# A convolution with a low-rank part on eight cores: two low-rank products move into the first unit, idle products stand on both sides of the norm, and ScalarE's list has another order

## Chip, cores and metric

One Trainium2 chip, eight cores, one image of the batch on each; the filter goes to all of them. The metric is the device time of the slowest core, in microseconds (us).

## What is computed

The reference adds to x a 3x3 convolution (stride 1, padding 1, 256 channels in and out) of the group-normalised x, with a filter that has a low-rank part:

```python
def _L0_conv_ref(x, W0, lora_A, lora_B):        # x (8, 256, 80, 80) float32
    base_out = _conv(x, W0)                      # W0 (256, 256, 3, 3)
    low = _conv(x, lora_A.reshape(8, 256, 3, 3))
    delta = jnp.einsum('or,brhw->bohw', lora_B, low)
    return base_out + 2.0 * delta
# _gn(v): (v - mean) / sqrt(var + 1e-5) over each group of 8 channels x 80 x 80
x = x + _L0_conv_ref(_gn(x), W0, lora_A, lora_B)
```

## The kernel before

The low-rank part is folded into the filter. TensorE multiplies lora_A by lora_B in ten float32 products (`DELTA_ORDER`, L1103), one for each channel block c and pair of taps m; each has its bank of PSUM (`DELTA_BANK`). VectorE adds each to the filter in SBUF (`merge(n)`, L693, in the order of `MERGE_ORDER`, counted by the semaphore `merged`). Products 0 to 5 come first, then two group sums for the statistics of channel block 0 (L1089), then products 6 to 9; 8 and 9 reuse banks and wait for merges 1 and 2.

The convolution goes by four output rows at a time through six points (a Winograd-like transform along the rows, none along the columns). The work comes in six units, each a pair of points of one half of the image. Activations and filter are split into a high and a low float16 part, so that there is a product high x high, one high x low and one low x high. A unit has 72 products of 400 columns on TensorE for each of the two channel blocks (L1121). The first two units, both with the pair `ENDS`, run interleaved: `FRONT` = (1,0), (0,0), (0,1), (1,1), as (unit, channel block). ScalarE saves the results of (1,0) at its end (`save_part`, L552), since (0,0) needs the same banks. In (1,0) the order is, for tile group 0: high x high (12 products), high x low (12), low x high (12); then the same for group 1. The first product into a bank waits until the low-rank product there has been merged (`merged`).

The scale of the filter's float16 parts comes from a norm: ScalarE squares the low-rank factors and the four parts of the filter (`w_square_sum(c, part)`, L476, each behind its transfer, L340) and sums them along the row; TensorE sums across the partitions (the norm, L1108, once `squares_ready` is at six); VectorE makes a power of two of it (`take_w_scale`, L823 to L839). Then ScalarE rounds the middle tap of the first filter part (L606), its other two taps (L609), and the other parts (`round_w`, L501); VectorE makes the low parts (`lo_w`, L845). Behind the norm TensorE runs eight products of zeros, 256 columns each, into an unused bank (L1113); another sixteen stand at the kernel's start.

Activations: ScalarE and VectorE take the statistics (`take_stats`, two quarters of each block, two passes over a quarter, the second with the first one's mean; `take_pieces`) and centre x in place (`centre`, L489 and L817). VectorE makes the transform (`start_transform`, `end_transform`, L869 and L887), ScalarE rounds to the high part (`round_first_hi`, L541; `round_hi`, L534), VectorE makes the low part (`round_lo`, L908). The statistics of block 1 write their unused outputs over the low-rank factors' SBUF, so ScalarE waits for all ten low-rank products ahead of them (`delta_ready`).

Everything is written out by hand: each engine works its list in program order, and semaphores tie the engines together. ScalarE's list around the change: statistics of block 0, a centring of 1600 elements, the root of the variance, squares of block 0 (two), the first rounding of (1,0), squares of block 1 (two), the second rounding, a centring of 1760, the filter's roundings, and so on.

Of the kernel before, what the change touches and what calls it, by code (L numbers as in the profile page):

```python
# [17 lines left out]
ACT = mybir.ActivationFunctionType  # L18
# [7 lines left out]
P = 128  # L26
# [7 lines left out]
NORM_BANK, NORM_COL = 0, CH  # L34


DELTA_ORDER = ((0, 0), (0, 1), (0, 3), (0, 4), (0, 2), (1, 0), (1, 1), (1, 2), (1, 3), (1, 4))
DELTA_BANK = (2, 4, 6, 0, 3, 5, 7, 1, 2, 4)
SUMS_BEHIND = 6
MERGE_ORDER = ((0, 0), (0, 1), (0, 3), (1, 3), (1, 4), (0, 4), (0, 2), (1, 0), (1, 1), (1, 2))  # L40

WARM_BANK, WARM_PRODUCTS, WARM_COLS = 6, 8, 256
# [48 lines left out]
FOLDED = 2 * NC  # L91
# [17 lines left out]
CENTRE_PARTS = (((1, 22), (22, 42)), ((0, 22), (22, 41), (0, 11), (11, 22)))  # L109

ACT_CENTRES = {(1, 0, 1): 1, (0, 0, 0): 2, (0, 0, 1): 3, (0, 1, 0): 4, (0, 1, 1): 5, (1, 1, None): 7}
# [15 lines left out]
def build(nc, x, w0t, lora_t, out):  # L127
# [3 lines left out]
    with ExitStack() as ctx:  # L131
# [320 lines left out]
        def _(act):  # L452
# [38 lines left out]
            def round_w(n):  # L491
                if n < FOLDED:

                    act.wait_ge(merged, (2, 6, 9, 5)[n])
# [97 lines left out]
            centre(0, 0, 1)  # L592
            take_root(0)
            for part in range(2):
                w_square_sum(0, part)
            act.wait_ge(scale_ready, 1)
            round_first_hi(1, 0, 0)
            for part in range(2):
                w_square_sum(1, part)
            round_first_hi(1, 0, 1)  # L600
            centre(1, 0, 0)
# [8 lines left out]
            round_w(1)  # L610
            round_hi(1, 0, 1)
            nc.scalar.activation(evac_scale[:], evac_table[:], ACT.Identity, scale=w_power[:]).then_inc(evac_ready, 1)
            centre(1, 0, 1)
# [7 lines left out]
            def amid_stats():  # L621
                for n in range(PRODS):
                    save_part(n)
                round_hi(0, 0, 1)

            take_stats(1, 1, amid_stats)
# [8 lines left out]
            centre(0, 1, 1)  # L635
# [40 lines left out]
        def _(dve):  # L676
# [301 lines left out]
            end_transform(1, 0, 0, 1)  # L978
            merge(3)
            merge(4)  # L980
            take_w_scale()
            merge(5)
            start_transform(1, 0, 1)
            end_transform(1, 0, 1)
            round_lo(1, 0, 0)
            for n in range(2):
                lo_w(n)
# [6 lines left out]
            round_lo(0, 0, 0)  # L994
            take_pieces(1, range(4, len(DVE_PIECES[1])))
            for n in range(2, FOLDED):
                lo_w(n)
# [80 lines left out]
        def _(pe):  # L1078
# [13 lines left out]
            for n, (c, m) in enumerate(DELTA_ORDER):  # L1092
                rows, cols = (2 * RANK, 2 * CH) if m < MERGES - 1 else (RANK, CH)
                if n == SUMS_BEHIND:
# [4 lines left out]
                if n >= 8:  # L1099

                    pe.wait_ge(merged, n - 7)
# [127 lines left out]
```

## Time and profile before

| | us |
|---|---|
| median of 3 runs (185.74 to 186.47) | 186.38 |
| profiled execution, device time | 185.7 |
| its span on the slowest core, core 5 | 183.5 |
| spans of the eight cores | 182.0 to 183.5 |
| TensorE busy (share of the span) | 171.8 (94%) |
| VectorE busy | 155.1 (85%) |
| ScalarE busy | 95.5 (52%) |
| GpSimd busy | 18.4 (10%) |

The profile is that of one execution; the rows below are of core 5 unless they name another. PE is TensorE's matmul, PEld its weight load, DVE VectorE, ACT ScalarE, POOL GpSimd, SP the engine that issues the loads and stores. The granted clock is given as a share of 2.4 GHz, so 0.50 is 1.2 GHz. The records of the even cores show 1.00 throughout, though their products last as long as those of the odd cores do where these show 0.50; clocks are therefore read from odd cores.

### The profile page before, as it was taken

What the parts mean: (1) busy time and instruction counts of PE and PEld (TensorE: products, weight loads), DVE (VectorE), ACT (ScalarE), POOL (GpSimd) and SP (SyncE); (2) the same over time, 40 slices, a digit from 0 to 9 for tenths busy, and PEclk for the clock granted to TensorE, in tenths of its full rate; (3) what the DMA queues carried; (4) which work ended last, traced back from release to release, by engine and by line L of the source; (5) the groups of instructions that cost most, each with busy time, mean ns of one, the idle gap of its engine ahead of it and who ended that gap; (6) DMA issues with size and microseconds to landing.
All of it is one profiled execution on the core that took longest, in us unless ns stands there. A gap on an engine that the chain in (4) does not pass through costs nothing.

```text
span 183.5 us, 2374 instructions; the slowest of 8 cores (182.0 to 183.5 us)
## 1 busy us (share of the span) xinstructions
PE 171.8 (94%) x932; PEld 96.9 (53%) x932; DVE 155.1 (85%) x200; ACT 95.5 (52%) x103; POOL 18.4 (10%) x54
## 2 busy tenths in 40 slices
PE   7199899999999999999999999999999999999980
PEld 4133444554555555555555555555555555555570
DVE  3045699999989999989999999998699993988982
ACT  3496898989869759926895196210821022000000
POOL 5000001100200500303060007000000000000000
PEclk9955555999999999999999999999999999999999
DMA  5999998000090394095479803990000098000826
GB/s 170 228 304 322 319 333 287 20 2 0 0 167 8 60 196 88 7 173 103 78 97 159 105 0 53 162 145 2 0 0 0 4 405 310 0 4 0 357 84 274
DMA packets 9514, 23.04 MB, mean 126 GB/s; under 512 B 520, under 2 KB 5648, under 8 KB 9104
## 3 DMA queue, kind: packets, MB, share of 16 engines
q0 software_dynamic: 6576, 7.28, 26.2%
q1 hardware_dynamic: 2928, 15.62, 25.2%
q8 instruction: 7, 0.11, 0.2%
q14 instruction: 3, 0.02, 0.0%
HBM read 9.07 MB, written 6.55 MB: 85 GB/s over the span
## 4 chain that ended last, share of the span: by engine, by line
PE 87%; DMA 4%; DVE 3%; ACT 2%; issue 1%; SPq 0%; POOL 0%; DVEq 0%; POOLq 0%
PE ps L1121 78%; PE ps L1103 9%; DMA prod<-lora_dram 4%; DVE xs L1074 2%; ACT prod L552 2%; PE ps L1089 1%; PE ps L1108 0%; POOL prod L388 0%; ACT w_hi L606 0%; SPq L355 0%; DVEq L131 0%; SPq L356 0%; DVE lora_bound L827 0%; DVE w_inverse L837 0%; DVE w_bound L831 0%
## 5 line engine op out<-in xcount | busy, mean ns | idle before, releaser
L1121 PE MATMUL ps<-u,w_hi 128*128 128x395 f16 (+3 forms) x588 | 104.4, 333 | 0.5 <-ACT w_hi L606 0.3
L1121 PEld LDWEIGHTS ps<-u,w_hi 128*128 128x128 f16 x588 | 57.4, 99 | 43.2 <-issue 1.5
L1121 PE MATMUL ps<-u,w_lo 128*128 128x395 f16 (+3 forms) x294 | 53.6, 329 | 0.0
L1121 PEld LDWEIGHTS ps<-u,w_lo 128*128 128x128 f16 x294 | 28.6, 98 | 20.2
L908 DVE SCALAR_TENSOR_TENSOR u<-t_rows,row_scale,u 128x1600 f16<-128x1600 f32 (+1 forms) x15 | 22.9, 1546 | 3.4 <-ACT u L534 2.5
L580 ACT ACTIVATE prod<-ps,bias,evac_scale 128x800 f32<-128x800 f32 x12 | 11.8, 1014 | 25.4 <-PE ps L1121 25.4
L534 ACT ACTIVATE u<-t_rows,row_scale 128x1600 f16<-128x1600 f32 (+1 forms) x13 | 18.4, 1421 | 3.6 <-DVE t_rows L887 1.8
L1103 PE MATMUL ps<-prod 16*128 16x512 f32 (+1 forms) x20 | 16.2, 994 | 4.0 <-DMA prod<-lora_dram 4.0
L719 DVE BATCH_NORM_STATS2 stats<-xs 128x6 f32<-128x400 f32 x16 | 8.1, 564 | 9.8 <-DMA xs<-x_dram 9.8
L869 DVE SCALAR_TENSOR_TENSOR common<-xs 128x1600 f32<-128x1600 f32 (+2 forms) x13 | 15.3, 1178 | 0.2 <-ACT xs L489 0.2
L1103 PEld LDWEIGHTS ps<-prod 16*128 16x128 f32 (+1 forms) x20 | 6.1, 325 | 12.2 <-issue 5.7
L489 ACT ACTIVATE xs<-xs,neg_mean 128x1600 f32<-128x1600 f32 (+4 forms) x7 | 10.7, 1542 | 3.2 <-DVE neg_mean L758 2.3
L578 ACT ACTIVATE prod<-ps,evac_scale 128x800 f32<-128x800 f32 x4 | 3.7, 922 | 14.4 <-PE ps L1121 14.4
L934 DVE SCALAR_TENSOR_TENSOR xs<-prod,xs 128x800 f32<-128x800 f32 x12 | 11.1, 983 | 0.0
L966 DVE TENSOR_TENSOR xs<-prod,xs 128x1600 f32<-128x1600 f32 x6 | 10.7, 1818 | 0.1
L1074 DVE SCALAR_TENSOR_TENSOR xs<-ps,evac_scale,xs 128x400 f32<-128x400 f32 (+2 forms) x20 | 9.4, 542 | 0.8 <-PE ps L1121 0.8
L1064 DVE SCALAR_TENSOR_TENSOR xs<-ps,evac_scale,xs 128x800 f32<-128x800 f32 x8 | 7.9, 1045 | 1.6 <-PE ps L1121 1.5
L442 POOL DMA_DIRECT2D common<-xs x4 | 6.8, 1832 | 21.5 <-ACT common L519 21.5
L894 DVE SCALAR_TENSOR_TENSOR t_rows<-common 128x800 f32<-128x800 f32 x8 | 7.9, 987 | 0.8 <-DMA common<-xs 0.7
L887 DVE SCALAR_TENSOR_TENSOR t_rows<-xs,common 128x400 f32<-128x400 f32 (+2 forms) x9 | 8.1, 897 | 0.3
L897 DVE SCALAR_TENSOR_TENSOR t_rows<-common 128x800 f32<-128x800 f32 x8 | 7.9, 982 | 0.0
L845 DVE SCALAR_TENSOR_TENSOR w_lo<-w_full,w_scale,w_hi 128x768 f16<-128x768 f32 x8 | 7.7, 1008 | 0.0
(102 smaller groups left out, 124.1 us busy)
## 6 DMA issues: line engine op xcount, KB each, us to landing
xs<-x_dram SPq DMA_DIRECT2D x6, 800.0 KB, 14.2
out_dram<-xs SPq DMA_DIRECT2D x3, 1600.0 KB, 6.0
common<-xs POOLq DMA_DIRECT2D x4, 800.0 KB, 10.3
xs<-x_dram SPq DMA_DIRECT2D x4, 400.0 KB, 17.3
prod<-spare POOLq DMA_DIRECT2D x4, 400.0 KB, 4.8
w_full<-w0t_dram SPq DMA_DIRECT2D x2, 768.0 KB, 15.1
prod<-spare POOLq DMA_DIRECT2D x2, 768.0 KB, 8.0
out_dram<-xs SPq DMA_DIRECT2D x1, 800.0 KB, 3.6
```

Of the source, the lines that this page charges most:

```text
L489: nc.scalar.activation(rows, rows, ACT.Identity, bias=neg_mean[:, c:c + 1]).then_inc(act_centred, 1)
L534: nc.scalar.activation(flat(u[:, s % 2, c, 0, tiles_of(g)]), flat(t_rows[:, c, tiles_of(g)]), ACT.Identity, scale=row_scale[:, c:c + 1]).t ...
L580: nc.scalar.activation(dst, src, ACT.Identity, scale=evac_scale[:, j:j + 1], bias=bias[:, SHARE_OF[j], co:co + 1]).then_inc(prod_ready, 1)
L719: nc.vector.bn_stats(stats[:, c, at:at + 2, :].rearrange("p n k -> p (n k)"), quarter(c, q)[:, piece * PIECE:(piece + 1) * PIECE]).then_in ...
L869: nc.vector.scalar_tensor_tensor(out=both_points(common[:, c, tiles], k), in0=two_rows(half, c, near, tiles, k), scalar=scalar, in1=two_ro ...
L887: nc.vector.scalar_tensor_tensor(out=both_points(t_rows[:, c, tiles], k), in0=two_rows(half, c, 0, tiles, k), scalar=A2 * B2, in1=both_poi ...
L908: nc.vector.scalar_tensor_tensor(out=flat(u[:, s % 2, c, 1, tiles_of(g)]), in0=flat(t_rows[:, c, tiles_of(g)]), scalar=row_scale[:, c:c + ...
L934: nc.vector.scalar_tensor_tensor(out=y, in0=plane(part[:, co, :]), scalar=scalar, in1=y, op0=ALU.mult, op1=ALU.add).then_inc(y_done, 1)
L966: nc.vector.tensor_tensor(y, part.rearrange("p c (t w) -> p c t w", w=W), y, ALU.add).then_inc(y_done, 1)
L1074: nc.vector.scalar_tensor_tensor(out=y, in0=src, scalar=evac_scale[:, at + row:at + row + 1], in1=y, op0=ALU.mult, op1=ALU.add).then_inc(y ...
L1103: nc.tensor.matmul(ps[:, DELTA_BANK[n], 0:cols], lora[0:rows, at:at + P], lora_bb[0:rows, 0:cols], start=True, stop=True).then_inc(delta_r ...
L1121: return nc.tensor.matmul(plane(ps[:, bank_of(k, co) + bank, 0:(t1 - t0) * W])[:, :, o0:o1], w[:, ci, UNITS[s][1][k], kw, co * P:(co + 1) ...
```

## The change

TensorE: the low-rank products are put in another order, and the last two of them, now (1,1) and (1,2) with 512 columns each, are issued inside the first unit, behind the twelve high x high and behind the twelve high x low products of group 0. They wait for merges 5 and 6, which free their banks. Nine idle products stand ahead of the norm, eight still behind it. The waits of the unit's first products on merges follow the new order.

ScalarE: the squares of block 0 stand ahead of all centring, with the root of the variance between them; the first squares of block 1 stand ahead of the first rounding of (1,0), the second ones behind it. The centring of 1600 elements is cut into two of 800, one behind the squares and one behind the filter's first roundings; the other centrings follow there. The statistics of block 1's second quarter are no longer split around the saving of (1,0)'s results but stand behind it.

VectorE: `take_w_scale` stands ahead of merges 3 to 5 instead of amid them; the low part of (1,0) and the filter's low parts 0 and 1 come ahead of the transform of group 1; the low parts 2 and 3 are spread between the statistics' pieces.

```diff
@@ -34,12 +34,15 @@
 NORM_BANK, NORM_COL = 0, CH
-DELTA_ORDER = ((0, 0), (0, 1), (0, 3), (0, 4), (0, 2), (1, 0), (1, 1), (1, 2), (1, 3), (1, 4))
-DELTA_BANK = (2, 4, 6, 0, 3, 5, 7, 1, 2, 4)
+DELTA_ORDER = ((0, 0), (0, 1), (0, 3), (0, 4), (0, 2), (1, 3), (1, 4), (1, 0), (1, 1), (1, 2))
+DELTA_BANK = (2, 4, 6, 0, 3, 5, 7, 1, 5, 7)
 SUMS_BEHIND = 6
-MERGE_ORDER = ((0, 0), (0, 1), (0, 3), (1, 3), (1, 4), (0, 4), (0, 2), (1, 0), (1, 1), (1, 2))
-WARM_BANK, WARM_PRODUCTS, WARM_COLS = 6, 8, 256
+MERGE_ORDER = ((0, 0), (0, 1), (0, 3), (0, 4), (1, 3), (1, 4), (0, 2), (1, 0), (1, 1), (1, 2))
+EARLY_DELTAS = 8
+WARM_BANK, WARM_COLS = 6, 256
+WARM_PRODUCTS = (9, 8)
 EARLY_BANK, EARLY_PRODUCTS = 7, 16
 W_PARTS = ((0, 6), (6, 9))
 TILE_ROWS = 4
@@ -106,9 +109,9 @@
-CENTRE_PARTS = (((1, 22), (22, 42)), ((0, 22), (22, 41), (0, 11), (11, 22)))
-ACT_CENTRES = {(1, 0, 1): 1, (0, 0, 0): 2, (0, 0, 1): 3, (0, 1, 0): 4, (0, 1, 1): 5, (1, 1, None): 7}
+CENTRE_PARTS = (((1, 22), (22, 32), (32, 42), (22, 42)), ((0, 22), (22, 41), (0, 11), (11, 22)))
+ACT_CENTRES = {(1, 0, 1): 2, (0, 0, 0): 3, (0, 0, 1): 4, (0, 1, 0): 5, (0, 1, 1): 6, (1, 1, None): 8}
 PRODS = 2 * NC
 PRODUCTS = [(k, co) for k in range(2) for co in range(NC)]
 LAST_PRODUCTS = [(k, co) for co in range(NC) for k in range(2)]
@@ -491,7 +494,7 @@
             def round_w(n):
                 if n < FOLDED:
-                    act.wait_ge(merged, (2, 6, 9, 5)[n])
+                    act.wait_ge(merged, (2, 4, 9, 6)[n])
                 else:
                     if n < FOLDED + 2 * NC:
@@ -589,16 +592,15 @@
             lora_square_sum(0, 0, TAPS * TAPS)
             lora_square_sum(1, TAPS * TAPS, TAPS * TAPS + 1)
             take_stats(0, 1)
-            centre(0, 0, 1)
+            w_square_sum(0, 0)
             take_root(0)
-            for part in range(2):
-                w_square_sum(0, part)
+            w_square_sum(0, 1)
+            w_square_sum(1, 0)
             act.wait_ge(scale_ready, 1)
             round_first_hi(1, 0, 0)
-            for part in range(2):
-                w_square_sum(1, part)
+            w_square_sum(1, 1)
             round_first_hi(1, 0, 1)
-            centre(1, 0, 0)
+            centre(0, 0, 1)
             act.wait_ge(w_scale_ready, 1)
             act.wait_ge(merged, 2)
@@ -608,9 +610,11 @@
             others = [w.rearrange("p (t n) -> p t n", t=TAPS)[:, 0:TAPS:2] for w in (w_part(w_hi, 0), g_tile(0))]
             nc.scalar.activation(others[0], others[1], ACT.Identity, scale=w_scale[:]).then_inc(whi_ready, 1)
             round_w(1)
+            centre(0, 0, 2)
+            nc.scalar.activation(evac_scale[:], evac_table[:], ACT.Identity, scale=w_power[:]).then_inc(evac_ready, 1)
+            centre(1, 0, 0)
+            centre(1, 0, 1)
             round_hi(1, 0, 1)
-            nc.scalar.activation(evac_scale[:], evac_table[:], ACT.Identity, scale=w_power[:]).then_inc(evac_ready, 1)
-            centre(1, 0, 1)
             act.wait_ge(delta_ready, NC * MERGES)
             take_stats(1, 0)
             round_w(2)
@@ -618,12 +622,10 @@
             round_hi(0, 0, 0)
             act.wait_ge(evac_ready, 1)
-            def amid_stats():
-                for n in range(PRODS):
-                    save_part(n)
-                round_hi(0, 0, 1)
-            take_stats(1, 1, amid_stats)
+            for n in range(PRODS):
+                save_part(n)
+            round_hi(0, 0, 1)
+            take_stats(1, 1)
             scale_even()
             centre(1, 1, 3)
             take_root(1)
@@ -632,7 +634,7 @@
             for k in range(2):
                 round_first_hi(0, 1, k)
             centre(0, 1, 0)
-            centre(0, 1, 1)
+            centre(0, 1, 3)
             round_hi(0, 1, 1)
             scale_odd()
             for c in range(NC):
@@ -976,15 +978,15 @@
                 merge(n)
             start_transform(1, 0, 0, 1)
             end_transform(1, 0, 0, 1)
+            take_w_scale()
             merge(3)
+            round_lo(1, 0, 0)
             merge(4)
-            take_w_scale()
             merge(5)
+            for n in range(2):
+                lo_w(n)
             start_transform(1, 0, 1)
             end_transform(1, 0, 1)
-            round_lo(1, 0, 0)
-            for n in range(2):
-                lo_w(n)
             for n in range(6, NC * MERGES):
                 merge(n)
             round_lo(1, 0, 1)
@@ -992,9 +994,9 @@
                 transform(0, 0, g)
             take_pieces(1, range(4))
             round_lo(0, 0, 0)
+            lo_w(2)
             take_pieces(1, range(4, len(DVE_PIECES[1])))
-            for n in range(2, FOLDED):
-                lo_w(n)
+            lo_w(3)
             round_lo(0, 0, 1)
             take_moments(1)
             take_scale(1, lambda: centre(1, 1, 2), lambda: start_transform(0, 1, 0, 0),
@@ -1089,27 +1091,35 @@
                 nc.tensor.matmul(ps[:, NORM_BANK, NORM_COL + columns.start:NORM_COL + columns.stop], group_ones[:], rows,
                                  start=True, stop=True).then_inc(sums_ready, 1)
-            for n, (c, m) in enumerate(DELTA_ORDER):
+            def delta(n):
+                (c, m), bank_free = DELTA_ORDER[n], (5, 6)
                 rows, cols = (2 * RANK, 2 * CH) if m < MERGES - 1 else (RANK, CH)
-                if n == SUMS_BEHIND:
-                    pe.wait_ge(consts_ready, CONSTS)
-                    pe.wait_ge(groups_ready, P // 32)
-                    group_sum(0, turn_in[:, 0:2], slice(0, 2))
-                    group_sum(1, dev_in[:, 0:1], slice(2, 3))
-                if n >= 8:
-                    pe.wait_ge(merged, n - 7)
+                if n >= EARLY_DELTAS:
+                    pe.wait_ge(merged, bank_free[n - EARLY_DELTAS])
                 at = 2 * m * CH + c * P
                 nc.tensor.matmul(ps[:, DELTA_BANK[n], 0:cols], lora[0:rows, at:at + P], lora_bb[0:rows, 0:cols],
                                  start=True, stop=True).then_inc(delta_ready, 1)
+            for n in range(SUMS_BEHIND):
+                delta(n)
+            pe.wait_ge(consts_ready, CONSTS)
+            pe.wait_ge(groups_ready, P // 32)
+            group_sum(0, turn_in[:, 0:2], slice(0, 2))
+            group_sum(1, dev_in[:, 0:1], slice(2, 3))
+            for n in range(SUMS_BEHIND, EARLY_DELTAS):
+                delta(n)
             pe.wait_ge(var_ready, 1)
+            for _ in range(WARM_PRODUCTS[0]):
+                nc.tensor.matmul(ps[:, NORM_BANK, NORM_COL:NORM_COL + WARM_COLS], warm[:, 0:P], warm[:, P:],
+                                 start=True, stop=True)
             pe.wait_ge(squares_ready, 2 * NC + 2)
             nc.tensor.matmul(ps[:, NORM_BANK, NORM_COL:NORM_COL + 2 * NC + 2], ones[:], squares[:],
                              start=True, stop=True).then_inc(norm2_ready, 1)
             pe.wait_ge(merged, 3)
-            for _ in range(WARM_PRODUCTS):
+            for _ in range(WARM_PRODUCTS[1]):
                 nc.tensor.matmul(ps[:, WARM_BANK, 0:WARM_COLS], warm[:, 0:P], warm[:, P:], start=True, stop=True)
             GROUPS = [(g * G_TILES, (g + 1) * G_TILES, g) for g in range(NG)]
@@ -1137,7 +1147,7 @@
                         for n, (k, co) in enumerate(PRODUCTS):
                             if s == 1 and w is w_hi and hl == 0:
-                                pe.wait_ge(merged, ((4, 5, 3, 6), (7, 8, 9, 10))[g][n])
+                                pe.wait_ge(merged, ((1, 2, 3, 4), (7, 9, 10, 8))[g][n])
                             if (s, ci) == (0, 0) and w is w_hi and hl + g == 0:
                                 pe.wait_ge(part_saved, n + 1)
@@ -1166,6 +1176,9 @@
                                              ci == (0 if s else NC - 1) and w is w_lo and kw == 2)
                             if g == NG - 1 and w is w_lo and (s, ci) != (0, 0):
                                 mm.then_inc(part_done if s else pe_done, 1)
+                        if (s, ci) == (1, 0) and w is w_hi and g == 0:
+                            delta(EARLY_DELTAS + hl)
             for k, co in PRODUCTS:
```

## Rows read from the trace of the kernel before

**Rows 1.** The page: TensorE's granted clock, in 40 slices of 4.59 us.

```profile
PEclk9955555999999999999999999999999999999999
```

**Rows 2.** Spans and mean granted clocks of cores 1 and 5.

```profile
core 1: 183.3 us, clock 0.931
core 5: 183.5 us, clock 0.932
```

**Rows 3.** Chain that ended last, in order: start us, us, what.

```profile
20.18 6.41 PE ps L1103 x8
26.59 0.54 PE ps L1108 x2
...
28.44 0.52 ACT w_hi L606
...
45.12 129.81 PE ps L1121 x765
```

**Rows 4.** TensorE's timeline: start us, us, line, operation, count, [idle before].

```profile
26.97 1.87 PE L1113 MATMUL ps<-warm 128*128 128x256 f16 x8
29.09 5.94 PE L1121 MATMUL ps<-u,w_hi 128*128 128x400 f16 x24 [0.25 <-ACT w_hi L606]
...
36.90 4.23 PE L1121 MATMUL ps<-u,w_hi 128*128 128x400 f16 x24
```

**Rows 5.** Stretches, cores 5, 1: us, PE busy, granted clock, DMA.

```profile
32.00:33.00 1.00, 1.00 (x6) 0.80 0.22 90
...
31.00:32.00 1.00, 1.00 (x5) 0.68 0.85 333
```

**Rows 6.** TensorE's timelines on core 1 (two rows) and core 7.

```profile
27.34 0.59 PE L1108 MATMUL ps<-squares,ones 128*128 128x6 f32 x2
...
29.91 5.17 PE L1121 MATMUL ps<-u,w_hi 128*128 128x400 f16 x24 [0.25 <-ACT w_hi L606]
...
27.21 0.59 PE L1108 MATMUL ps<-squares,ones 128*128 128x6 f32 x2
```

**Rows 7.** Line 1103, 22-23 us: ns min/median/max, first and last start.

```profile
L1103 PE MATMUL ps<-prod x3: 1056/1056/1056, 21.1 to 22.8; 16*128 16x512 f32 x3
```

**Rows 8.** ScalarE's timeline, core 5.

```profile
19.18 1.63 ACT L489 ACTIVATE xs<-xs,neg_mean 128x1600 f32<-128x1600 f32 x1 [2.32 <-DVE neg_mean L758]
...
23.10 0.61 ACT L541 ACTIVATE u<-t_rows,row_scale 128x400 f16<-128x400 f32 x1
23.62 1.47 ACT L476 ACTIVATE w_lo<-w_full 128x1536 bf16<-128x1536 f32 x1
...
25.82 0.18 ACT L476 ACTIVATION_READ_ACCUMULATOR w_lo<-w_full 128x1 f32 x1
...
33.23 1.52 ACT L459 ACTIVATE prod<-xs 128x1600 bf16<-128x1600 f32 x1
...
38.81 0.96 ACT L534 ACTIVATE u<-t_rows,row_scale 128x800 f16<-128x800 f32 x1 [0.56 <-DVE t_rows L887]
...
41.68 3.38 ACT L552 ACTIVATE prod<-ps,evac_scale 128x800 f32<-128x800 f32 x4 [0.39 <-PE ps L1121]
```

**Rows 9.** Transfers of filter block 1, time to landing; cores 5, 1, 7.

```profile
L340 SPq DMA_DIRECT2D w_full<-w0t_dram x2: 695/695/695, 6.6 to 7.3; - x2
...
DMA to landing us min/median/max: 16.6/16.6/16.6
...
L340 SPq DMA_DIRECT2D w_full<-w0t_dram x1: 1041/1041/1041, 6.2 to 6.2; - x1
...
DMA to landing us min/median/max: 17.7/17.7/17.7
...
L340 SPq DMA_DIRECT2D w_full<-w0t_dram x1: 669/669/669, 6.7 to 6.7; - x1
...
DMA to landing us min/median/max: 16.5/16.5/16.5
```

**Rows 10.** VectorE's timeline, core 5: merges ahead of the scale.

```profile
26.04 1.08 DVE L693 SCALAR_TENSOR_TENSOR w_full<-ps,w_full 128x512 f32<-128x512 f32 x2
```

## The prediction

> **What bounds the kernel now.** I read the digits of the granted clock first, then the spans of the cores, then the chain of waits in order of time, and last each engine around the place that the change touches.
>
> The clock row has fives from about 9 to 32 us and nines behind [rows 1]: TensorE works through the low-rank products and the start of the first unit at 1.2 GHz. The cores end close together, core 5 last at 183.5 us, core 1 at 183.3 [rows 2]. The chain [rows 3] runs over TensorE: low-rank products, the last eight instructions of them from 20.18 to 26.59, the norm until 27.13, a string of one-column steps on VectorE, ScalarE's rounding of the middle tap from 28.44, and convolution products from 29.09 on. The stretch from 45.12 is one piece of 129.81 us of products. So whatever shifts the end of the first front unit shifts the end of the kernel, if ScalarE and VectorE keep up. Two sums count: when the first product starts, and how much TensorE does from there.
>
> The clock adds a third. The first 24 products take 5.94 us, the same number later 4.23 [rows 4]. On core 5 the second from 32 to 33 us has a mean clock of 0.80, so it rose near 32.4; on core 1 the second from 31 to 32 has 0.68, so near 31.6 [rows 5]. That is 5.4 us after core 5's first idle product at 26.97. Time at 1.2 GHz behind the first product costs half of itself: (32.4 - 29.09) / 2 = 1.65 us on core 5; on core 1, whose first product starts at 29.91 [rows 6], it is 0.85.
>
> **Part 1: two products go into the first unit.** Low-rank products are float32 and come as two instructions each. Three 512-column ones in a row start at 21.1 and, last, 22.8 [rows 7]: 0.85 us each, 1.7 a product, at 1.2 GHz. The two moved ones now have 512 columns both (the 256-column one has changed place with an earlier one): 2 x 1.7 = 3.4 us at 1.2 GHz, 1.7 at 2.4 GHz, estimated with the factor of two that the clock has. In the unit nothing hides them: TensorE has no gap there. What of them runs below full speed is in the clock's term already, since that term is half of the time at 1.2 GHz whatever runs in it. Bounds: 1.7 if the pass from float16 to float32 weights is free, 2.1 if each of the four instructions waits 0.1; none of these rows has such a pass. I take 1.7, as the float32 instructions start 0.85 apart, no more than their columns take. Their waits are for merges 5 and 6, which VectorE reaches a few steps behind the filter's scale, while the twelve products ahead of the first moved one still run; queued behind such a wait would be the whole unit.
>
> **Part 2: what leaves the front.** Ahead of the norm only one 256-column and one 512-column product remain behind the group sums: 20.1 + 2 x 0.43 + 2 x 0.85 = 22.7. The nine idle products then take, at eight in 1.87 us [rows 4], some 2.0: TensorE is free at 24.7 where the norm now starts at 26.59. That is a gain of 1.9 us only if the squares are there. They are the next thing late.
>
> **Part 3: ScalarE's order.** Today ScalarE idles 2.3 us, centres (19.18), squares channel block 0, rounds the first half (23.10), squares block 1 (23.62) and has read the last accumulator at 26.00 [rows 8]. The new order puts the first part of block 1's squares ahead of that rounding. It looks like a gain of the whole centring, 1.6 us, but that square waits for its filter. The transfers of block 1, issued at 6.6 and 7.3, land 16.6 us later: at 23.2 and 23.9 [rows 9]. So ScalarE, early with block 0, stops until 23.2, with the rounding that now stands behind it. From the starts in rows 8 the square takes 23.62 to 25.09, 1.47 to the next instruction; the rounding 0.52; the second square with its accumulator 25.09 to 26.00, 0.91. New end of the squares: 23.25 + 1.47 + 0.52 + 0.91 = 26.15, against 26.00 today. The squares come no earlier; what is won is the delay of the norm behind them, 26.59 - 26.2 = 0.4 us. On core 1 the transfer is issued at 6.2 and lands at 23.9 [rows 9], which gives 26.9 against a norm at 27.34 [rows 6]: 0.4 too. On core 7 it lands at 6.7 + 16.5 = 23.2, which gives 26.2 against 27.21: 1.0.
>
> VectorE is free then, for the two merges that it does from 26.04 to 27.12 [rows 10] now stand behind the scale. They are not lost: they run amid the unit, and the low parts and transforms that follow come some 0.8 us later; the products that read them start later too, by part 1. ScalarE has its second rounding and the halved centring (half of a 1.63 us one, 0.8) done by 27.7, ahead of the scale at about 28.0. So the first product comes 0.4 earlier on cores 5 and 1, 1.0 on core 7.
>
> **Part 4: the idle products.** The eight behind the norm stay. The nine ahead of it cost nothing, as TensorE would wait for the squares until 26.2 anyway; if the squares were ready before 24.7 they would hold the norm up by what is left of them. Do they bring the clock up earlier? They last 2.0 us, and then TensorE stands idle for 1.5. Today eight idle products, a gap of a quarter of a microsecond and 3.3 us of products stand ahead of core 5's rise [rows 4, 5]; a burst of 2.0 with a longer gap behind it is less than that. I take no gain; the other bound is that the clock is up at the first product, 1.65 on core 5 and 0.85 on core 1. The Trainium skill, "TensorE: Matmul & The Clock Gate", Part 1, has it that "the default state is throttled, and activity releases the throttle". By that sentence alone the nine would help, and rival 1 has the time; the rows show that not all activity does it, as the float32 products stay at 0.50 from 9 us on.
>
> **Part 5: ScalarE behind.** Its statistics of the second block wait until all ten low-rank products are done, so they move behind the second moved one. From there to the first part that ScalarE has to save, TensorE has 12 + 24 + 3 = 39 products at 4.23 / 24 = 0.176, 6.9 us. ScalarE has the statistics, two roundings of the filter and a rounding of a tile: from 33.23 to 39.77, less a wait of 0.56, 6.0 us today [rows 8]. Cover 0.9 us. The saving itself, 3.38 us from 41.68, keeps its pace. The last quarter's statistics, whose first pass stands ahead of the saving today, move behind it whole; the second block's scale comes later by that pass, as long as the 1.52 us one at 33.23, and by the delay of the unit, which moves its users too. I price it at nothing; rival 3 has the other case.
>
> **The sum.** On cores 5 and 1: + 1.7 - 0.4 = + 1.3 us. On core 7: + 0.7. The slowest core of a run is now one, now another, since rise and landing differ, so I take + 1.2. The profiled execution took 185.7 us, a span of 183.5 and 2.2 around it; that gives 186.9. It was 0.7 below the median of the runs, 186.38. From the median: 187.6, 0.6% slower.
>
> **Rivals.**
> 1. The nine idle products count, and the clock is up when the unit starts. For it: they are the very kind that stands ahead of the rise now. Against: the gap of 1.5 us. Core 5: 1.3 - 1.65 = - 0.3; core 1: 1.3 - 0.85 = + 0.4, so 183.7 against today's 183.5 for the slowest: + 0.2, 186.6 us.
> 2. Not slower: the filter's second block has landed when ScalarE asks for it, at about 21.6. Then the squares end while the idle products run, the norm starts at 24.7, and VectorE, free at 26.0, starts the scale 1.1 us earlier than at 27.1; TensorE is dense from 22.7 and the clock up. Core 1, the least favoured: 1.7 - 1.1 - 0.85 = - 0.3, 183.0 against 183.5: - 0.5, 185.9 us. It decides at a landing 1.6 us earlier than core 5's; against it, cores 1, 5 and 7 have 23.2 to 23.9.
> 3. Slower still: the cover of part 5 is gone, or the float32 products amid the unit bring the clock down. The rows show the clock low beside such products, never what they do to a high one. A fall that lasts as long as the rise took, 3.9 to 5.4 us, would cost half of it, 2.0 to 2.7: 189.6 to 190.3; a late ScalarE alone 0.5 to 1, 188.1 to 188.6.
>
> That the change doesn't do what it says is the forecast's own case in one point: the squares move ahead in the text and not in time.
>
> **How the numbers follow.** The forecast has 0.62, its own spread + 0.7 to + 1.7 us; rival 1 0.15, rival 2 0.08, rival 3 0.15. A measurement of this kernel can tell about 0.5%, 0.93 us, from no change. Three quarters of the forecast's spread lie above that: slower 0.47 + 0.15, less a little, 0.61. Within 0.5%: the rest of the forecast, rival 1 and most of rival 2, 0.32. Faster 0.07. The range reaches from below rival 1 to a late ScalarE: 186.2 to 188.8.
>
> **What would show it.** Right: an idle stretch of ScalarE ahead of block 1's first square, ended by the filter's transfer; the norm 0.3 to 1.0 us earlier in its core than the end of the old products; an idle TensorE between the nine products and the norm; two float32 products of 0.85 us amid the first unit; the end of that unit 0.7 to 1.7 us later; the clock's rise still behind the first product. Wrong: squares complete before 25 us, a clock at 1.00 when the unit starts, or a first unit that ends no later than now.

## The result and the profile after

The changed kernel took 187.86 us (187.18 to 188.12, median of four runs), the kernel before 186.08 in the same rounds: ratio 1.0083, 95% interval 1.006 to 1.0106, slower. Forecast: 187.6, slower by 0.6%. The profiled execution took 188.12, a span of 185.8 on core 5. A few executions of some kernels below fell into a slower state of the chip; they are left out of the times and ratios.

The page's clock row (TensorE's granted clock, 40 slices) and two cores' spans:

```profile
PEclk9999999999999999999999999999999999999997
...
core 1: 185.2 us, clock 0.927
core 5: 185.8 us, clock 0.993
```

Core 5's record has no slice at half speed, where [rows 1] had one of 1.2 GHz until 32 us; its products nonetheless last as long as at 1.2 GHz (the x11 below). This time the record of core 5 is the one not to be read; core 1's falls to 0.50 and agrees with the durations. The chain that ended last, core 5 (start us, us, what):

```profile
6.72 16.74 DMA w_full<-w0t_dram
...
26.46 0.61 PE ps L1119 x2
...
29.55 3.83 PE ps L1131 x11
33.38 1.05 PE ps L1101 x2
34.42 2.14 PE ps L1131 x12
36.56 1.05 PE ps L1101 x2
37.62 6.73 PE ps L1131 x39
44.43 3.39 ACT prod L555 x4
47.87 129.81 PE ps L1131 x765
```

Where [rows 3] had low-rank products ahead of the norm, a transfer of the filter now stands: the squares wait for it. The moved products are the two rows of 1.05 us at 33.38 and 36.56. The last piece is the same 129.81 us, and starts at 47.87 instead of 45.12. Over the eight cores that piece starts at 43.84 to 45.44 before, mean 44.85, and at 46.53 to 47.87 after, mean 46.97: 2.1 us later. (The two profiled executions differ by 2.4 us, since that of before lay 0.3 below the median of these rounds and that of after 0.3 above its own; the medians differ by 1.8, and the ratio says 1.5.)

ScalarE on core 5 (start us, us, line, operation, [idle before]) shows the stop for the filter, against [rows 8]:

```profile
21.36 0.18 ACT L479 ACTIVATION_READ_ACCUMULATOR w_lo<-w_full 128x1 f32 x1
23.49 1.48 ACT L479 ACTIVATE w_lo<-w_full 128x1536 bf16<-128x1536 f32 x1 [1.94 <-DMA w_full<-w0t_dram]
...
26.22 0.19 ACT L479 ACTIVATION_READ_ACCUMULATOR w_lo<-w_full 128x1 f32 x1
...
44.43 0.93 ACT L555 ACTIVATE prod<-ps,evac_scale 128x800 f32<-128x800 f32 x1 [0.88 <-PE ps L1131]
```

It is done with block 0 at 21.5, waits 1.94 us, and the squares are complete at 26.4. At 44.43 ScalarE has waited 0.88 us for the products that it saves: the cover of part 5 held.

TensorE on core 1, and its granted clock there (us, PE busy, clock, DMA share, GB/s):

```profile
22.83 2.10 PE L1116 MATMUL ps<-warm 128*128 128x256 f16 x9
26.09 0.59 PE L1119 MATMUL ps<-squares,ones 128*128 128x6 f32 x2 [1.16 <-ACT w_lo L479]
...
28.66 3.86 PE L1131 MATMUL ps<-u,w_hi 128*128 128x400 f16 x12 [0.26 <-ACT w_hi L608]
32.45 1.12 PE L1101 MATMUL ps<-prod 16*128 16x512 f32 x2
33.51 2.21 PE L1131 MATMUL ps<-u,w_hi 128*128 128x400 f16 x12
35.65 1.12 PE L1101 MATMUL ps<-prod 16*128 16x512 f32 x2
36.70 2.21 PE L1131 MATMUL ps<-u,w_lo 128*128 128x400 f16 x12
38.74 4.23 PE L1131 MATMUL ps<-u,w_hi 128*128 128x400 f16 x24
```

```profile
31.00:32.00 1.00, 1.00 (x5) 0.56 0.61 243
32.00:33.00 1.00, 1.00 (x6) 1.00 0.24 98
```

The first product comes at 28.66 where [rows 6] had 29.91, but the clock rises at 31.9 instead of 31.6 [rows 5]. So time at 1.2 GHz behind the first product grows from 1.7 to 3.2 us; half of the growth, 0.75, goes back. The price of a moved product is read between starts: 1.05 us from 35.65 to 36.70, and 0.1 ahead of it, since the twelve products before it take 2.14 us to its start and the twelve behind it 2.04 to the next; 2.3 for the two.

One more term shows here. In the kernel before, ScalarE on core 1 came to the saving straight from a pass of statistics, with no idle ahead:

```profile
42.02 3.36 ACT L552 ACTIVATE prod<-ps,evac_scale 128x800 f32<-128x800 f32 x4
```

It started 0.66 us behind the start of the product that it waits for; on core 5, where ScalarE had been idle [rows 8], that is 0.37. In the changed kernel the pass stands behind the saving and the distance is 0.43 on every core. So 0.2 us come back on core 1 (cores 0, 4 and 7 had a like delay before). The last piece on this core starts at 47.02, against 45.44: +1.58 = -1.25 (first product) + 0.75 (clock) + 2.3 (two moved products) - 0.2 (saving), within 0.05.

Only core 3 has the clock up at the first product (twelve products in 0.33 and 2.09 us). Nothing separates the nine idle products from the norm there. That alone does not tell it apart: on core 4 the gap is 0.07 us, and its first twelve take 4.37 us, 1.2 GHz. Core 3:

```profile
24.43 2.10 PE L1116 MATMUL ps<-warm 128*128 128x256 f16 x9
26.32 0.43 PE L1119 MATMUL ps<-squares,ones 128*128 128x6 f32 x2
...
29.43 0.33 PE L1131 MATMUL ps<-u,w_hi 128*128 128x400 f16 x1 [0.97 <-ACT w_hi L608]
29.95 2.09 PE L1131 MATMUL ps<-u,w_hi 128*128 128x395 f16 x11 [0.20 <-ACT w_hi L611]
```

### The profile page after: what moved, and what is told of

Read it like the earlier page. It is cut to its first block, busy times and chain, and to the rows that moved or that the text cites. A ratio compares the mean times of both kernels' runs of the same rounds, so it can differ in the third digit from the quotient of the medians.

```text
span 185.8 us, 2393 instructions; the slowest of 8 cores (184.9 to 185.8 us)
## 1 busy us (share of the span) xinstructions
PE 173.1 (93%) x941; PEld 97.4 (52%) x941; DVE 155.2 (84%) x200; ACT 96.0 (52%) x104; POOL 18.7 (10%) x54
## 4 chain that ended last, share of the span: by engine, by line
PE 78%; DMA 9%; ACT 3%; SPq 3%; DVE 3%; issue 2%; POOL 0%; DVEq 0%; ACTq 0%; POOLq 0%
PE ps L1131 77%; DMA w_full<-w0t_dram 9%; DVE xs L1076 2%; ACT prod L555 2%; SPq L353 1%; PE ps L1101 1%; SPq L343 1%; ACT w_lo L479 0%; PE ps L1119 0%; POOL prod L391 0%; ACT u L544 0%; ACT w_hi L608 0%; SPq L361 0%; SPq L358 0%; DVEq L134 0%
## 5 line engine op out<-in xcount | busy, mean ns | idle before, releaser
L1101 PE MATMUL ps<-prod 16*128 16x512 f32 (+1 forms) x20 | 14.9, 903 | 3.9 <-DMA prod<-lora_dram 3.9
L492 ACT ACTIVATE xs<-xs,neg_mean 128x800 f32<-128x800 f32 (+5 forms) x8 | 10.9, 1382 | 0.2 <-DVE neg_mean L782 0.2
L1101 PEld LDWEIGHTS ps<-prod 16*128 16x128 f32 (+1 forms) x20 | 5.6, 297 | 9.9 <-issue 4.8
L445 POOL DMA_DIRECT2D common<-xs x4 | 6.8, 1832 | 22.8 <-ACT common L522 22.8
```

Of the source, the lines that this page charges most:

```text
L492: nc.scalar.activation(rows, rows, ACT.Identity, bias=neg_mean[:, c:c + 1]).then_inc(act_centred, 1)
L1101: nc.tensor.matmul(ps[:, DELTA_BANK[n], 0:cols], lora[0:rows, at:at + P], lora_bb[0:rows, 0:cols], start=True, stop=True).then_inc(delta_r ...
```

## The experiments

**1. The price of the moved products.** They are left out, so part of the low-rank filter is not computed; the merges of the two taps add an older product, and ScalarE's statistics of block 1 wait for eight products instead of ten. The front stays as changed.

```diff
-DELTA_BANK = (2, 4, 6, 0, 3, 5, 7, 1, 5, 7)
+DELTA_BANK = (2, 4, 6, 0, 3, 5, 7, 1, 5, 5)
...
-                        if (s, ci) == (1, 0) and w is w_hi and g == 0:
-                            delta(EARLY_DELTAS + hl)
```

> The changed kernel without its two moved low-rank products: they are left out, and the merges of those two taps add an older product in their place, so part of the low-rank filter is not computed. All else as in the changed kernel. If the moved products are what makes it slower, the time falls by their place in the first unit, 2.2 us in the changed kernel's trace (two times 1.06 us and some refill): 185.4 to 186.0 us, at or a little below the kernel before, since the earlier norm is then a pure gain. If ScalarE's or VectorE's order costs the time, it stays above 187 us.

Measured: 185.04 us, ratio 0.9935 [0.9908, 0.9962]. TensorE, core 5:

```profile
25.17 0.59 PE L1119 MATMUL ps<-squares,ones 128*128 128x6 f32 x2 [0.40 <-ACT w_lo L479]
```

Against the changed kernel's 1.0083 that is 1.48%, 2.8 us, +- 0.65 when both intervals are taken together; the 2.3 of the trace lies inside. What is left of the change gains 0.65%, 1.2 us. In this execution the filter came earlier (the norm waits 0.40 us instead of 1.45), so its front flatters the change somewhat.

**2. The changed kernel again**, in the rounds of experiments 8 and 10.

> The changed kernel once more, on the chip and in the rounds of the two runs beside it, so that they can be compared with it directly. Both theories: 1.006 to 1.011 of the kernel before.

Measured: 187.53 us, ratio 1.0087 [1.007, 1.0104]. The loss stands on another occasion too. In this traced execution the last piece starts at 45.12 to 47.67 us on the eight cores, mean 45.88: only 1.0 later than before on the mean, but 2.2 on the latest core, 7, whose first twelve products take 4.37 us, 1.2 GHz. On cores 3 and 5 the clock is up at the first product, on core 5 behind a gap of 0.24 us. Here the loss lies with the cores that had the late rise, 6 and 7.

**3. Without the nine idle products ahead of the norm.**

```diff
-WARM_PRODUCTS = (9, 8)
+WARM_PRODUCTS = (0, 8)
```

> The changed kernel without the nine idle products ahead of the norm; the eight behind it stay. If they only fill a wait for the squares, the time is that of the changed kernel within 0.3% (187.3 to 188.4 us), and the clock still rises behind the first product on nearly all cores. If they bring the clock up earlier, it gets slower by up to half of the time between first product and rise, 1 to 2 us, and no core has the clock up when the unit starts.

Measured: 188.6 us, ratio 1.013 [1.0104, 1.0156]. The first of the two expectations misses: the nine are worth 1.013 - 1.0083 = 0.47%, 0.9 us, with 0.1 to 0.8% as the bounds of both intervals together. The gap behind them, in the changed kernel 1.45 us on core 5 and 0.6 or more on six cores, does not make them worthless. How they help is not shown by this run.

**4. Sixteen ahead, so that no gap is left.**

```diff
-WARM_PRODUCTS = (9, 8)
+WARM_PRODUCTS = (16, 8)
```

> The changed kernel with sixteen idle products ahead of the norm in place of nine, 3.4 us, so that TensorE stands idle for less than 0.3 us between the last early low-rank product and the unit. If the gap of 0.5 to 1.5 us is what kept the nine from raising the clock, the clock is up at or near the first product on all cores, the unit's first twelve products take 2.1 us instead of 3.7 to 4.4, and the time falls by 0.7 to 1.5 us, to 186.4 to 187.2, less where the idle products hold up the norm by up to 0.9 us. If only the products behind the norm count, the rise stays 31 to 33 us into the span and the time is 187.9 to 188.4.

Measured: 187.04 us, ratio 1.0047 [1.0025, 1.007]. TensorE on core 1:

```profile
24.27 3.20 PE L1116 MATMUL ps<-warm 128*128 128x256 f16 x16
27.30 0.28 PE L1119 MATMUL ps<-squares,ones 128*128 128x6 f32 x2
27.45 1.03 PE L1123 MATMUL ps<-warm 128*128 128x256 f16 x8
29.57 0.33 PE L1131 MATMUL ps<-u,w_hi 128*128 128x400 f16 x1 [1.09 <-ACT w_hi L608]
30.09 2.09 PE L1131 MATMUL ps<-u,w_hi 128*128 128x395 f16 x11 [0.20 <-ACT w_hi L611]
```

All eight cores have eleven products in 2.09 us at the start of the unit, 2.4 GHz. On core 1 the eight idle products take 1.03 us instead of 1.87, so the clock was up at 27.4, and the 1.09 us of idleness ahead of the first product did not lower it. The gain over the changed kernel is 0.36%, less than the clock alone would give, since the sixteen hold the norm: ScalarE has read its last accumulator at 26.97 on core 1 and at 25.76 on core 6, and the norm starts at 27.30 and 26.87.

**5. Squares of block 1 that wait for no transfer**: they read x, which is there, so block 1 of the filter is left out of the norm; VectorE waits for the filter itself.

```diff
-                act.wait_ge(w_loaded[c][part], 16)
+                if c == 0:
+                    act.wait_ge(w_loaded[c][part], 16)
+                else:
+                    src = quarter(0, 2)[:, 0:(t1 - t0) * CH]
```

> The changed kernel with the squares of the filter's second block taken over a part of x that has landed long ago: block 1 of the filter is left out of the norm, VectorE waits for its transfer itself. If the transfer is what holds up the norm (23.2 to 23.9 us), the squares end near 24.4, the norm comes behind the nine idle products near 25.0, VectorE is free near 25.9, the first product comes near 27.5 to 28.0, 0.5 to 1.2 us earlier, and since TensorE has no gap the clock is up when the unit starts: in all 1.5 to 2.5 us below the changed kernel, 185.4 to 186.4 us. If something else sets the start of the unit, it stays above 187.3 us.

Measured: 187.31 us, ratio 1.0052 [1.0033, 1.0071], a miss. Core 5, TensorE and ScalarE:

```profile
24.76 0.43 PE L1126 MATMUL ps<-squares,ones 128*128 128x6 f32 x2
...
27.86 4.37 PE L1138 MATMUL ps<-u,w_hi 128*128 128x400 f16 x12 [0.95 <-ACT w_hi L612]
```

```profile
25.84 0.63 ACT L548 ACTIVATE u<-t_rows,row_scale 128x400 f16<-128x400 f32 x1 [1.44 <-DVE t_rows L896]
```

The transfer was the last wait ahead of the norm, which now starts at 24.76. The next one is close behind: ScalarE's second rounding waits 1.44 us for VectorE's transform and its centring follows, so TensorE stands idle for 0.95 us ahead of the unit, and twelve products take 4.37 us, 1.2 GHz to their end. On cores 0 to 4 the clock was up at the unit (spans 183.4 to 183.7); 5, 6 and 7 had the late rise, and 5 and 6 (184.7 and 184.8) set the time.

**6. Both squares of block 1 in a row**, the first rounding behind them.

```diff
             w_square_sum(1, 0)
+            w_square_sum(1, 1)
             act.wait_ge(scale_ready, 1)
             round_first_hi(1, 0, 0)
-            w_square_sum(1, 1)
             round_first_hi(1, 0, 1)
```

> The changed kernel with the first rounding of the activations behind both squares of the filter's second block, not between them. If those squares set the norm, it comes 0.5 us earlier (one rounding, 0.52), the gap between the nine idle products and the norm shrinks to 0.3 to 1.0 us, the first product comes 0.3 to 0.5 us earlier, and the time falls by 0.4 to 1.0 us, to 186.9 to 187.5 (with a higher clock on some cores). If VectorE or the second rounding sets the start, nothing changes.

Measured: 187.55 us, ratio 1.0072 [1.0043, 1.0101]: not to be told from the changed kernel, a miss. Norms come at 24.5 to 25.8, 0.7 earlier on the mean of the cores (25.88 to 25.15), and cores 3 and 5 of one execution differ where their lists do not:

```profile
28.71 4.18 PE L1131 MATMUL ps<-u,w_hi 128*128 128x400 f16 x12 [0.95 <-ACT w_hi L608]
...
28.95 0.33 PE L1131 MATMUL ps<-u,w_hi 128*128 128x400 f16 x1 [1.00 <-ACT w_hi L608]
29.47 2.09 PE L1131 MATMUL ps<-u,w_hi 128*128 128x395 f16 x11 [0.19 <-ACT w_hi L611]
```

The first row is core 3, the others are core 5. Nine idle products, the norm and eight more without a gap bring the clock up ahead of the unit on some cores and not on others; with sixteen and eight it was up on all (experiment 4). The slowest core, 3, is one with the late rise.

**7. The new lists alone**: ScalarE and VectorE as changed, all ten low-rank products ahead of the norm.

```diff
-            for n in range(SUMS_BEHIND, EARLY_DELTAS):
+            for n in range(SUMS_BEHIND, NC * MERGES):
                 delta(n)
...
-WARM_PRODUCTS = (9, 8)
+WARM_PRODUCTS = (0, 8)
```

> ScalarE's and VectorE's lists of the changed kernel with the low-rank products of the kernel before: all ten ahead of the norm, in the old order and banks, and eight idle products behind it. If the lists neither gain nor cost, as the squares wait for the filter's second block and the norm waits for the low-rank products until 26.6 us, the time is that of the kernel before within 0.3%. If the lists are the loss, it is 0.5 to 1% slower; if they are a gain that the moved products eat up, it is 0.3% or more faster.

Measured: 187.57 us, ratio 1.0069 [1.0048, 1.009], a miss. TensorE on core 4:

```profile
29.07 2.46 PE L1131 MATMUL ps<-u,w_hi 128*128 128x400 f16 x6 [0.25 <-DVE w_full L695]
31.74 4.93 PE L1131 MATMUL ps<-u,w_hi 128*128 128x400 f16 x18 [0.21 <-ACT w_hi L504]
```

With the old order of merges the filter's rounding `round_w(1)` waits for merge 6, which the new list reaches late; TensorE stops after six products on every core, for 0.2 us here and up to 0.7 on core 3. So the run does not answer its question.

**8. The same with merges 3 to 5 in a row behind the scale.**

```diff
-            merge(3)
-            round_lo(1, 0, 0)
-            merge(4)
-            merge(5)
+            for n in range(3, 6):
+                merge(n)
+            round_lo(1, 0, 0)
```

> The new lists of ScalarE and VectorE with all ten low-rank products ahead of the norm, as before the change, and only eight idle products behind it; merges 3 to 5 stand in a row behind the filter's scale, so that no rounding waits for them. Theory (the loss is the two products in the unit; the lists gain only behind a norm that is free earlier): the norm stays held by the low-rank products at 26.0 to 27.2, the first product comes at most 0.3 us earlier, ratio to the kernel before 0.997 to 1.003. Rival (the lists themselves cost or gain, whatever TensorE does): ratio off 1 by over 0.4%, as in the run that left the merges spread.

Measured: 186.28 us, ratio 1.0024 [1.0008, 1.004]. The norm stands at 25.4 to 27.3. The lists alone cost 0.1 to 0.4%; they gain nothing while TensorE's products hold the norm, and experiment 7's loss was the late merge.

**9. From the kernel before: the norm ahead of the last low-rank product**, block 1's squares in a row, nothing moved into the unit, eight idle products behind. The scale stands ahead of merge 4, ScalarE's centring of 1600 elements in its wait for the filter's second block, and the statistics behind the saving.

```diff
+                if n == 9:
+                    pe.wait_ge(var_ready, 1)
+                    pe.wait_ge(squares_ready, 2 * NC + 2)
+                    nc.tensor.matmul(ps[:, NORM_BANK, NORM_COL:NORM_COL + 2 * NC + 2], ones[:], squares[:],
+                                     start=True, stop=True).then_inc(norm2_ready, 1)
```

> The kernel before with three moves: the norm stands ahead of the last low-rank product (256 columns), which stays outside the unit; the centring of 1600 elements stands in ScalarE's wait for the filter's second block and both squares of that block follow in a row; the scale stands ahead of VectorE's fourth merge. By the theory the norm comes near 25.8 us and the first product 0.4 to 0.6 us earlier, with nothing added to the unit: 185.6 to 186.0 us against 186.2, 0.1 to 0.35% faster. If the start of the unit is set by something else, or ScalarE's longer list behind it runs late, no change or slower by up to 0.5%.

Measured: 186.0 us, ratio 0.9988 [0.9968, 1.0008]: no change, a miss. TensorE's own idle products hold the unit: on core 5 the middle tap is rounded at 28.25, and the first product starts at 29.03.

**10. The same with four idle products.**

```diff
-WARM_BANK, WARM_PRODUCTS, WARM_COLS = 6, 8, 256
+WARM_BANK, WARM_PRODUCTS, WARM_COLS = 6, 4, 256
```

> From the kernel before: the squares in a row ahead, the norm ahead of the last low-rank product, that product and four idle products in place of eight behind the norm, no product moved into the unit. Theory: with eight, the idle products ended after the rounded middle tap and held the unit by some 0.5 us; with four the first product comes at about 28.3 us, and with the same rise of the clock the time is 0.3 to 0.5 us below the kernel before, 0.997 to 0.999. Rival (the eight are needed for the clock): the rise comes later by as much, and the time is the same or up to 0.3% longer.

Measured: 185.72 us, ratio 0.9995 [0.9982, 1.0009]: the rival rather than the theory's 0.997 to 0.999. Core 5 in experiment 9, then here:

```profile
27.35 1.89 PE L1112 MATMUL ps<-warm 128*128 128x256 f16 x8
29.03 4.82 PE L1120 MATMUL ps<-u,w_hi 128*128 128x400 f16 x24
```

```profile
27.46 1.03 PE L1112 MATMUL ps<-warm 128*128 128x256 f16 x4
28.36 6.29 PE L1120 MATMUL ps<-u,w_hi 128*128 128x400 f16 x24
```

The first product comes 0.67 us earlier and the 24 end 0.8 later: the clock rises later by more than was won. On the other cores the 24 take 5.4 to 6.95 us. On the mean of the eight cores the first product comes 0.55 us earlier and the 24 end 0.1 later.

**11. The norm between the eighth and the ninth low-rank product**: twelve idle products ahead, the last two low-rank ones in place of the eight behind, none in the unit; lists as in experiment 8, against which the edit is shown.

```diff
-WARM_PRODUCTS = (0, 8)
+WARM_PRODUCTS = (12, 0)
...
-            for n in range(SUMS_BEHIND, NC * MERGES):
+            for n in range(SUMS_BEHIND, EARLY_DELTAS):
                 delta(n)
...
+            for n in range(EARLY_DELTAS, NC * MERGES):
+                delta(n)
             pe.wait_ge(merged, 3)
```

> The changed kernel with the low-rank products as before the change, but the norm between the eighth and the ninth: twelve idle products ahead of the norm without a gap, and the last two products, 512 and 256 columns, behind it in place of the eight idle ones; none in the unit. Theory (the price was the two products in the unit; float16 products without a gap bring the clock up and the float32 ones do not bring it down again): the norm stands at 26 to 26.5, the two products take 2.9 us at the low clock or 1.7 at the high one, inside the 2.6 us of the filter's scale and rounding; the first product starts at about 28.8 to 29.3, and the unit lasts as long as in the kernel before or up to 1.7 us less: 184.6 to 186.0, ratio 0.992 to 0.999. Rival (float32 products behind the idle ones keep the clock from rising): the first 24 products take 6 us or more and the time is that of the kernel before or above, 1.000 to 1.005.

Measured: 187.2 us, ratio 1.0067 [1.0048, 1.0087], above even the rival. The two products take 2.92 us on all cores, 1.2 GHz; the first product comes at 28.9 to 30.3, and the 24 take 5.5 to 7.1 us.

**12. The same with sixteen.**

```diff
-WARM_PRODUCTS = (12, 0)
+WARM_PRODUCTS = (16, 0)
```

> The same with sixteen idle products in place of twelve: 0.9 us more at the low clock, which would hold the norm on the cores whose squares are there by 26. Theory (what raises the clock is the length of the dense float16 stretch): the clock is up at the first product on more cores, and first product and clock together give 0.992 to 0.999, within 0.3% of the run with twelve. Rival (float32 products keep it from rising): 1.003 to 1.008, above the run with twelve, since the norm is only later.

Measured: 188.03 us, ratio 1.0101 [1.0078, 1.0124], above the run with twelve, as the rival has it, and above the rival's range too. Core 0, TensorE and its granted clock:

```profile
23.60 3.51 PE L1115 MATMUL ps<-warm 128*128 128x256 f16 x16
26.95 0.28 PE L1118 MATMUL ps<-squares,ones 128*128 128x6 f32 x2
27.16 1.55 PE L1100 MATMUL ps<-prod 16*128 16x512 f32 x4
29.24 0.33 PE L1132 MATMUL ps<-u,w_hi 128*128 128x400 f16 x1 [0.52 <-DVE w_full L695]
29.73 5.76 PE L1132 MATMUL ps<-u,w_hi 128*128 128x395 f16 x23 [0.17 <-ACT w_hi L611]
```

```profile
29.00:30.00 1.00, 0.60 (x3) 1.00 0.97 342
30.00:31.00 1.00, 1.00 (x6) 0.66 0.84 336
31.00:32.00 1.00, 1.00 (x5) 0.50 0.18 70
...
33.00:34.00 1.00, 1.00 (x6) 0.64 0.00 0
34.00:35.00 1.00, 1.00 (x8) 1.00 0.00 0
```

The sixteen did bring the clock up: the two low-rank products take 1.55 us, not 2.92. Then it falls to 0.50 near 30.3, amid the unit, and rises again near 33.7. Cores 2, 4, 5 and 7 show the same short 1.57 to 1.82 us and then eighteen products in 4.7 to 4.9 us, where 3.2 would be full speed; on cores 1, 3 and 6 it was never up before the unit. In experiment 4, with eight idle float16 products in that place and an even longer idle stretch on core 1, it stayed up.

## Why the prediction came out, step by step

**Direction and size.** + 1.2 us was forecast, 0.83% of 186.08 = 1.5 came, and that what is moved into the unit costs more than the front gives is what experiment 1 shows: 0.9935 without the two products, 1.0083 with them. Three terms of the sum were off all the same, and that they offset each other is luck.

**Part 1, mis-sized.** Each moved product takes 1.05 us at 2.4 GHz, not 0.85, and 0.1 is lost ahead of it: 2.3 for the two, above the upper bound of 2.1, where 1.7 was taken. The step that failed is taking the pass between float16 and float32 products as free. Halving as such holds where float32 instructions stand in a row: in experiment 12 on core 0, at 2.4 GHz, a 512-column instruction with another float32 one behind it takes 0.43 us from start to start, half of 0.85; the first of the row takes 0.53. In the unit the first of a pair takes 0.53 as well, and the second, with a float16 product behind it, 0.52. So 0.1 us is lost three times: ahead of the pair, in its first instruction and in its second. The rows of before had float32 products in a row only. The end of the unit, named as 0.7 to 1.7 us later, came 2.1 later on the mean of the cores in the one trace and 1.0 in the other (experiment 2).

**Parts 2 and 3, right in mechanism, wrong in what it is worth.** ScalarE stops for the filter's second block, TensorE idles 1.45 us behind the nine products, and on core 5 the squares end at 26.4 (forecast 26.15; the landing was at 23.46 instead of 23.2). On cores 1 and 7 the wait for the transfer ended at 23.1 and 22.8, ahead of the 23.9 and 23.2 read from the rows of before, and the first product comes 0.5 us earlier on the mean of the eight cores (29.07 to 28.55). But the step "what is won is the delay of the norm" counts each microsecond whole. The clock's rise did not come along: on core 1, 1.25 us of earlier start were worth 0.5. Experiment 10 shows the same with nothing moved: 0.55 won on the mean of the cores, and all of it lost to the later rise.

**Part 4, wrong.** "I take no gain" from the nine idle products: without them the kernel is 0.47% slower still (experiment 3), about 0.9 us, against the other bound of 0.85 on core 1 and 1.65 on core 5. The step that failed is to give nothing to a burst because a gap follows it. How the nine help stays open: the clock is up at the first product on core 3 in the one trace and on cores 3 and 5 in the other, and these are not the cores that set the time. Without the nine the change costs 1.3%, 2.4 us, twice what the sum had; it came out near by luck, because the 0.9 of the idle products stands against the 0.6 that the moved ones cost more and against the start that was not worth its microseconds.

**Part 5, right on core 5.** 0.9 us of cover, 0.88 measured. That the saving was already late on four cores of the kernel before, by 0.3 to 0.4 us on 0, 1, 4 and 7, and that the new list takes this away, the part did not see.

**The rivals.** Rival 1's mechanism is real once no gap is left (experiment 4), and even then the kernel is 0.47% slower than before, since the moved products cost 2.3 and the idle ones hold the norm. Rival 2's condition was made in experiment 5: the norm came at 24.8, but the next wait, VectorE's transform, stood 1 us behind, a step that the rival left out; 1.0052, not its 185.9. Of rival 3, the saving held, and float32 products amid the unit did not bring a high clock down: the twelve behind each take 2.14 and 2.04 us to the next start. In experiment 12, with two of them and an idle stretch between the norm and the unit, a high clock did fall. The Trainium skill, "TensorE: Matmul & The Clock Gate", Part 1, has it that "the default state is throttled, and activity releases the throttle": experiment 4 agrees, for float16 products of zeros, on all eight cores; experiment 12 shows a stretch of work that did not keep it released here.

**What stays open.** Why equal lists get an early rise on one core and a late one on the next (experiment 6). Whether in experiment 12 it is the float32 type, the sixteen rows or the idle stretch behind them that lets the clock fall. No version that computes the whole filter beats the kernel before: the nearest two, experiments 9 and 10, are equal to it.

## What to carry to other kernels

Work taken off a start that waits anyway and put into a dense stretch is paid there in full, and at the higher clock it costs more than half of what it cost at the lower one; look for its price between rows of that same clock. An earlier start is worth its microseconds only if the clock's rise comes along: read the time to the end of the first dense stretch, not to its first product. Idle float16 products in a wait ahead of the norm were worth 0.5% (experiment 3); useful float32 ones in place of those behind the norm left the clock low or let it fall (experiments 11 and 12).

## What the runs showed of the hardware

- Two float32 instructions of 512 columns, 16 rows deep: 1.05 us at 2.4 GHz between float16 products, and 0.1 lost ahead of them; 1.7 at 1.2 GHz in a row. In a row at 2.4 GHz one takes 0.43 (experiment 12, core 0).
- The clock fell from 1.00 to 0.50 amid a dense stretch of float16 products, after two float32 products and 0.5 us of idleness had stood ahead of it (experiment 12, core 0). With float16 products of zeros there instead and 1.09 us of idleness it stayed up (experiment 4, core 1).
- Sixteen, one and eight such products without a gap brought the clock up on eight cores of eight; nine, one and eight on some (experiments 5 and 6, and cores 3 and 4 of the changed kernel).
- The record of the granted clock can read 1.00 throughout on a core whose products take twice as long, on core 5 here and on even cores before; the durations tell.
